# A graph layer and a mixture of experts in one kernel: written-out order for the first tiles, a rearranged order for the rest

### What does this kernel compute?

```python
# x: (8, 1024, 128), adj: (8, 1024, 1024), all float32; HID = 256, 6 experts, top 2, width 128
x = x + gnn(layernorm(x), adj)
x = x + ffn(layernorm(x))

def gnn(x, adj):
    h = (1.0 + eps) * x + einsum('bnm,bmd->bnd', adj, x)
    return relu(h @ W1 + b1) @ W2 + b2

def ffn(f):
    p = softmax(relu(f @ rw1 + rb1) @ rw2 + rb2)
    top_w, top_i = top_k(p, 2)
    weights = softmax(top_w)
    h1 = relu(einsum('bsd,edh->bseh', f, ew1) + eb1)
    h2 = relu(einsum('bseh,ehf->bsef', h1, ew2) + eb2)
    out = einsum('bsef,efo->bseo', h2, ew3) + eb3
    return sum(out[top_i] * weights)
```

### Which lines change?

The first tiles of every engine's stream are written out by hand, and the loop starts at `i = 0` with another order within the turn. `existing` becomes `in_turn`, which also drops a step that was already emitted. Loads are reordered, the gate rows' write and reads are separate steps, the third expert weight has its own semaphore, and VectorE no longer computes `adj_low` for blocks of tile 1. The small buffers of both norms have two halves. TensorE has two more waits. GpSimd's and ScalarE's streams are rearranged in the same way as those shown.

```diff
-        bn1 = sb("bn1", [P, HB, 6])
+        bn1 = sb("bn1", [P, 2, HB, 6])
...
-            return "dve" if n < MB and n % 2 == 1 or MB <= n < 2 * MB and n % 4 == 3 else "pool"
+            return "dve" if n < MB and n % 2 == 1 else "pool"
...
-        def existing(step):
-            def of_tile(t, *rest):
-                if 0 <= t < NT:
-                    step(t, *rest)
+        def in_turn(step):
+            tiles_done = {}
+            def of_tile(t, *which):
+                if t == tiles_done.get(which, 0) and t < NT:
+                    tiles_done[which] = t + 1
+                    step(t, *which)
...
+            def read_gates(t, i):
+                if i == 0:
+                    sp.wait_ge(s_gw, 16 * (t + 1))
                 if t >= 2:
-                    sp.wait_ge(s_h2e, E * (t - 1))
-                for i in range(3):
...
+                    sp.wait_ge(s_h2e, E * (t - 2) + 2 * i + 2)
...
# SyncE, before the loop
-            load_x_perm(0)
-            load_x_perm(1)
-            sp.dma_start(eps_col ...)
-            load_adj(sp, 0, (0, 1))
-            sp.dma_start(W1_raw, W1) ...
-            (biases) load_adj(sp, 1, range(Q)) (W2, rw2, b2, e3, rw1, e1, e2)
-            load_x(0) load_x(1)
+            sp.dma_start(eps_col ...)
+            load_W1()
+            load_x_perm(0)
+            reload_adj(0)
+            load_x_perm(1)
+            reload_adj(1)
+            load_biases()
+            load_rw1()
+            load_x_perm(2)
+            load_x(0)
+            load_weights()
+            load_x_perm(3)
+            load_e3()
+            reload_adj(2)
+            load_x(1)
+            load_e1()
+            load_x_perm(4)
+            load_e2()
+            load_x(2)
+            reload_adj(3)
...
# SyncE, the turn
-            for i in range(-3, NT + 2):
+            for i in range(0, NT + 2):
+                read_gates(i, 1)
+                read_gates(i, 2)
+                load_x(i + 3)
                 load_x_perm(i + 5)
+                reload_adj(i + 4)
                 store_y(i - 2)
-                if i >= 0:
-                    load_x(i + 2)
-                spread_gates(i)
-                if i >= -2:
-                    reload_adj(i + 4)
+                write_gates(i + 1)
+                read_gates(i + 1, 0)
...
# VectorE (the loop before is printed above)
+            ln1_stats(0)
+            ln1_offset(0)
+            ln1_stats(1)
+            transpose_adj(0, 0)
+            transpose_adj(0, 1)
+            transpose_adj(0, 2)
+            ln1_offset(1)
+            transpose_adj(0, 3)
+            transpose_adj(0, 4)
+            adj_low(0, 1)
...
+            adj_low(0, 7)
+            transpose_adj(1, 0)
+            ln1_stats(2)
+            transpose_adj(1, 1)
+            h_lo(0)
...
+            for i in range(0, NT + 1):
+                ln2_offset(i + 1)
+                finish(i - 1)
+                expert_gate(i, 0)
+                expert_gate(i, 1)
+                transpose_adj(i + 2, 7)
+                transpose_adj(i + 3, 0)
+                transpose_adj(i + 3, 1)
+                x_lo(i + 1)
+                h1_low(i, 3)
+                ln1_offset(i + 4)
+                transpose_adj(i + 3, 2)
+                expert_gate(i, 2)
+                expert_gate(i, 3)
+                less_max(i + 1)
+                transpose_adj(i + 3, 3)
+                top_two(i + 1)
+                h_lo(i + 2)
+                h1_low(i, 5)
+                gate_parts(i + 1)
+                expert_gate(i, 4)
+                transpose_adj(i + 3, 4)
+                transpose_adj(i + 3, 5)
+                expert_gate(i, 5)
+                transpose_adj(i + 3, 6)
+                residual(i + 2)
+                h1_low(i + 1, 1)
+                ln2_stats(i + 2)
+                ln1_stats(i + 5)
...
# TensorE: gin1 (c == 0, t >= 1) also waits for s_rh, gates_transposed for s_h1
+            for i in range(0, NT):
+                expert2(i, 2)
                 xn2_transposed(i + 1)
+                expert3(i, 0)
+                expert3(i, 1)
+                aggregate(i + 2, 3)
+                router1(i + 1)
+                expert2(i, 3)
+                aggregate(i + 2, 4)
+                logits(i + 1)
+                expert3(i, 2)
+                aggregate(i + 2, 5)
+                aggregate(i + 2, 6)
+                aggregate(i + 2, 7)
+                expert2(i, 4)
+                expert3(i, 3)
+                expert1(i + 1, 0)
+                gin1(i + 2, 0)
+                gin1(i + 2, 1)
+                expert2(i, 5)
+                expert1(i + 1, 1)
+                gates_transposed(i + 1)
+                gin2(i + 2)
+                expert3(i, 4)
+                expert3(i, 5)
+                expert2(i + 1, 0)
+                expert1(i + 1, 2)
+                expert1(i + 1, 3)
+                expert2(i + 1, 1)
+                expert_biases(i)
+                aggregate(i + 3, 0)
+                aggregate(i + 3, 1)
+                aggregate(i + 3, 2)
+                expert1(i + 1, 4)
+                expert1(i + 1, 5)
```

More of the change, by code:

```diff
@@ L82, in build @@
         x2 = sb("x2", [P, 4, KT, P])
-        bn1 = sb("bn1", [P, HB, 6])
-        mv1 = sb("mv1", [P, HB, 2])
-        ve1, rstd1, off1 = (sb(n, [P, HB]) for n in ("ve1", "rstd1", "off1"))
+        bn1 = sb("bn1", [P, 2, HB, 6])
+        mv1 = sb("mv1", [P, 2, HB, 2])
+        ve1, rstd1, off1 = (sb(n, [P, 2, HB]) for n in ("ve1", "rstd1", "off1"))
         hT_hi, hT_lo = sb("hT_hi", [P, TN], F32R), sb("hT_lo", [P, TN], F32R)
         h1T = sb("h1T", [P, NH, TN])
-        bn2 = sb("bn2", [P, KT, 6])
-        mv2 = sb("mv2", [P, KT, 2])
-        ve2, rstd2, off2 = (sb(n, [P, KT]) for n in ("ve2", "rstd2", "off2"))
+        bn2 = sb("bn2", [P, 2, KT, 6])
+        mv2 = sb("mv2", [P, 2, KT, 2])
+        ve2, rstd2, off2 = (sb(n, [P, 2, KT]) for n in ("ve2", "rstd2", "off2"))
         xn2 = sb("xn2", [P, KT, P])
@@ L121, in build @@
         s_w = sem("weights_in")
+        s_e3 = sem("e3_in")
         s_clear = sem("paddings_cleared")
@@ L242, in _ @@
         def _(sp):
-            @existing
+            @in_turn
             def load_x_perm(t):
@@ L264, in store_y, with write_gates @@
                     .then_inc(s_out[h], 16)
-            @existing
-            def spread_gates(t):
+            @in_turn
+            def write_gates(t):
                 sp.wait_ge(s_gte, t + 1)
                 sp.dma_start(gate_dram[t % 2], gT[3 * E:4 * E, :]).then_inc(s_gw, 16)
-                sp.wait_ge(s_gw, 16 * (t + 1))
+            @in_turn
+            def read_gates(t, i):
+                if i == 0:
+                    sp.wait_ge(s_gw, 16 * (t + 1))
                 if t >= 2:
-                    sp.wait_ge(s_h2e, E * (t - 1))
-                for i in range(3):
-                    rows = gate_dram[t % 2:t % 2 + 1, 2 * i:2 * i + 2, :].rearrange("a e n -> a (e n)")
-                    dst = gate_all[:, t % 2, 2 * i:2 * i + 2, :].rearrange("p e n -> p (e n)")
-                    sp.dma_start(dst, rows.broadcast_to([P, 2 * TN])).then_inc(s_ga[t % 2][i], 16)
+                    sp.wait_ge(s_h2e, E * (t - 2) + 2 * i + 2)
+                rows = gate_dram[t % 2:t % 2 + 1, 2 * i:2 * i + 2, :].rearrange("a e n -> a (e n)")
+                dst = gate_all[:, t % 2, 2 * i:2 * i + 2, :].rearrange("p e n -> p (e n)")
+                sp.dma_start(dst, rows.broadcast_to([P, 2 * TN])).then_inc(s_ga[t % 2][i], 16)
@@ new lines, in reload_adj, with load_biases @@
+            @in_turn
+            def reload_adj(t):
+                if t >= 2:
+                    sp.wait_ge(s_tp, (t - 1) * MB)
+                load_adj(sp, t, (2, 3) if t == 0 else range(Q))
+            def load_biases():
+                sp.wait_ge(s_clear, 4)
+                rows = {name: bias_rows[where, :] for name, (_, where) in cols.items()}
+                for dst, src in ((rows["rb1"][:, 0:RH], rb1.rearrange("(a p) -> a p", a=1)),
+                                 (rows["b1"], b1.rearrange("(c p) -> c p", p=P)),
+                                 (rows["eb1"], eb1), (rows["eb2"], eb2), (rows["eb3"], eb3)):
+                    sp.dma_start(dst, src).then_inc(s_brow, 16)
@@ new lines, in load_weights, with load_W1 @@
+            def load_weights():
+                for dst, src in ((W2_sb[:, :, :], W2.rearrange("(c p) n -> p c n", p=P)),
+                                 (rw2_sb[0:RH, :], rw2),
+                                 (rw2_sb[RH:RH + 1, :], rb2.rearrange("(a n) -> a n", a=1)),
+                                 (b2_row[:, :], b2.rearrange("(a n) -> a n", a=1).broadcast_to([P, P]))):
+                    sp.dma_start(dst, src).then_inc(s_w, 16)
+            def load_W1():
+                sp.dma_start(W1_raw, W1).then_inc(s_wraw[0], 16)
@@ new lines, in load_rw1, with load_e1, load_e2, load_e3 @@
+            def load_rw1():
+                sp.dma_start(rw1_raw[:, 0:RH], rw1).then_inc(s_wraw[1], 16)
```

(290 more changed lines are left out.)

218 lines of the change are left out of this document (61 added, 157 removed).

### Where does the old version spend its time?

How to read it: one execution, slowest core, us unless ns; L and a number is a source line. 1 busy time by engine, 2 the same in 40 slices (tenths; PEclk the granted TensorE clock), 3 DMA queues, 4 the chain that set the end, 5 groups by cost and what they waited for, 6 DMA issues and landing times.

```text
span 497.0 us, 7787 instructions
## 1 busy us (share of the span) xinstructions
PE 432.0 (87%) x2462; PEld 364.4 (73%) x2462; DVE 406.2 (82%) x1117; ACT 317.6 (64%) x613; POOL 326.2 (66%) x277
## 2 busy tenths in 40 slices
PE   0006757999999999999999999999999999999997
PEld 0004636887878787888888787878787877779886
DVE  1209777899999999999999999999999797967563
ACT  1305737877685958676777777695958656565662
POOL 0406796969596877777777959597777765753221
PEclk9999789899999999999999999999999999999999
DMA  9990974887859393939495977959392924040431
GB/s 171 193 226 27 164 139 75 204 137 202 161 169 193 132 208 119 211 89 245 85 246 113 217 146 190 172 165 195 134 208 75 224 77 138 1 149 1 151 127 44
DMA packets 70373, 73.57 MB, mean 148 GB/s; under 512 B 3912, under 2 KB 64092, under 8 KB 70332
## 3 DMA queue, kind: packets, MB, share of 16 engines
q1 hardware_dynamic: 69276, 72.02, 65.6%
q10 hardware_dynamic: 1056, 1.05, 1.1%
HBM read 68.66 MB, written 4.39 MB: 147 GB/s over the span
## 4 chain that ended last, share of the span: by engine, by line
PE 46%; DVE 38%; SPq 6%; issue 6%; POOL 2%; ACT 1%; DMA 1%; DVEq 0%
PE bank L773 11%; PE bank L775 10%; PE bank L774 10%; PE bank L875 8%; DVE h2e L521 6%; DVE adjT L439 5%; DVE pr L550 4%; PE bank L833 3%; DVE bn L494 2%; DVE dm L554 2%; DVE top L558 2%; PE bank L884 2%; DVE h1e_lo L511 2%; DVE hT_lo L475 2%; DVE best_at L556 2%
## 5 line engine op out<-in xcount | busy, mean ns | idle before, releaser
L360 POOL TENSOR_TENSOR adj_lo<-adjT,adj_hi 128x512 fp32r<-128x512 f32 x122 | 165.3, 1375 | 49.5 <-ACT adj_hi L651 49.5
L368 POOL TENSOR_TENSOR h1e_lo<-h1e,h1e_hi 128x512 fp32r<-128x512 f32 x48 | 61.8, 1288 | 67.3 <-ACT h1e L726 67.3
L875 PE MATMUL bank<-e_sb,h2e 128*128 128x128 f32 x768 | 101.3, 278 | 2.6 <-DVE h2e L521 2.6
L875 PEld LDWEIGHTS bank<-e_sb,h2e 128*128 128x128 f32 x768 | 94.6, 191 | 11.6 <-DVE h2e L521 8.4
L651 ACT ACTIVATE adj_hi<-adjT 128x512 fp32r<-128x512 f32 x128 | 79.7, 628 | 33.8 <-DVE adjT L439 32.0
L439 DVE STREAM_TRANSPOSE adjT<-raw 128x512 f32<-128x512 f32 x128 | 85.5, 688 | 2.9 <-POOL adj_lo L360 2.9
L773 PE MATMUL bank<-adj_hi,xn_lo 128*128 128x512 f32 x128 | 56.9, 445 | 26.7 <-POOL adj_lo L360 26.5
L521 DVE SCALAR_TENSOR_TENSOR h2e<-bank,neg_eb,gate_all 128x512 f32<-128x512 f32 x96 | 70.1, 732 | 8.6 <-DMA gate_all<-gate_rows 2.7
L725 ACT ACTIVATE h1e_hi<-bank,bias_cols 128x512 fp32r<-128x512 f32 x96 | 64.7, 674 | 9.3 <-PE bank L775 9.0
L726 ACT ACTIVATE h1e<-bank,bias_cols 128x512 f32<-128x512 f32 x96 | 65.0, 677 | 0.0
L658 ACT ACTIVATE x_perm<-x_perm,off,rstd 128x128 f32<-128x128 f32 x64 | 26.4, 482 | 40.7 <-DVE off L464 40.7
(11 more groups left out here) (113 smaller groups left out, 832.4 us busy)
## 6 DMA issues: line engine op xcount, KB each, us to landing
raw<-adj SPq DMA_DIRECT2D x62, 512.0 KB, 11.7
gate_all<-gate_rows SPq DMA_DIRECT2D x48, 512.0 KB, 5.1
x_perm<-x SPq DMA_DIRECT2D x64, 64.0 KB, 9.2
x<-x SPq DMA_DIRECT2D x16, 256.0 KB, 9.6
y_out<-y SPq DMA_DIRECT2D x16, 256.0 KB, 9.3
raw<-adj ACTq DMA_DIRECT2D x2, 512.0 KB, 6.8
gate_all<-L_ffn_expert_w SPq DMA_DIRECT2D x2, 384.0 KB, 8.0
e_sb<-L_ffn_expert_w SPq DMA_DIRECT2D x1, 384.0 KB
```

Source lines behind the costliest of these rows:

```text
L360: nc.gpsimd.tensor_tensor(adj_lo[:, n % SLOTS, :], adjT[:, n % RING, :], adj_hi[:, n % SLOTS, :].bitcast(F32), ALU.subtract) \
L368: nc.gpsimd.tensor_tensor(h1e_lo[:, e % 2, :], h1e[:, e % 2, :], h1e_hi[:, e % 2, :].bitcast(F32), ALU.subtract).then_inc(s_h1lo["pool"], 1)
L875: last = mm(acc[:, n], h2e[:, e % 2, n], e3_sb[:, e, :], start=(e == 0 and k == 0), stop=False, skip_group_check=True)
```

### How long did it take before?

| what | value |
|---|---|
| time, median of 3 (lowest, highest) | 497.31 us (493.98, 498.35) |
| profiled execution: its own time, its span | 498.78 us, 497.0 us |
| TensorE matmul busy | 432.0 us (87%) |
| VectorE busy | 406.2 us (82%) |
| GpSimd busy | 326.2 us (66%) |
| ScalarE busy | 317.6 us (64%) |
| moved by DMA | 73.57 MB, mean 148 GB/s |

### Faster or slower?

Run time went down by 2.7%.

The changed kernel takes 482.88 us (median of 4 runs, 481.18 to 484.23) against 495.91 us of the kernel before, measured again beside it (median of 4, 493.98 to 498.35). The ratio is 0.9733 with a 95% interval of 0.9672 to 0.9794, so 13.0 us were gained.

A forecast was written before the change was run, and what follows sets the result against it. The prediction took TensorE to bound the steady stretch and the order of VectorE's stream to decide the filling. Its sum was 497.3 - 17 - 3.5 + 1 = 477.8 us, taken as 477, between 466 and 487 us.

The forecast's parts named there:

- The transposes start about 17 us earlier: Filling: tile 0's eight transposes, put behind tile 1's statistics, wait only for the diagonal (20.9 us) instead of 37.97 us.
- It counts in full: Filling: the transposes' start, about 17 us earlier, was all counted as gain, since nothing overlaps that gap in the kernel before.
- The hand-written order takes 2 to 5 us of idling: Filling proper, from 41 us to full load: the hand-written order removes 2 to 5 us of TensorE's idling; 3.5 us counted.
- The repeated order cannot gain much, I put it at zero: Steady part: TensorE idles only 1.6 us per 100, some 5 us; gain put at zero, give or take 6 us.
- The feared way to the other side: Steady part: TensorE waits for VectorE 1.6 us more in each of 15 tiles, 24 us, ending at 501 us; slower 0.04.
- 370.6 / 15 = 24.7 us per tile: Steady stretch of the kernel before: time per tile, taken from y appearing between 122.9 and 493.5 us.
- 1 us back for a wait for tile 2's adjacency: Filling: transfers come compressed, so an earlier start may wait for tile 2's adjacency; 1 us of the gain taken back.
- The drain's idle time: End of the kernel: the drain was said to keep its work, with no gain entered in the sum.
- The filling was put at 19.5 us: Filling in all: 17 us from the earlier transposes and 3.5 us of idling, less 1 us for transfers.

### Why was the prediction right in sum and wrong in three of its terms?

**The cause of the gain.** 13.0 us were gained (495.9 to 482.9). With the new filling and the old repeated order the kernel took 488.7 us, so 7.1 us come from the filling and the remaining 5.8 us go with the repeated order. The filling gained because VectorE no longer stands 16.4 us in front of the statistics of tile 2, whose x was issued at 30.3 us behind the weights. That this wait was the loss is shown by issuing only the x of tiles 2 and 3 earlier, with all compute streams in their old order: 482.3 us, the ratio 0.9752. This gained 13.6 us, nearly twice what the written-out filling brought.

**"The transposes start about 17 us earlier": right.** They start at 20.94 instead of 37.97 us, 17.0 us.

**"It counts in full": wrong, the failed step of the filling.** Only 10.3 us reached TensorE: its first aggregation began at 30.54 instead of 40.84 us. The prediction followed the chain over VectorE and GpSimd and did not ask what else stands at the head of TensorE's own stream. There the biases' transposition waited until 30.33 us, because the new order of the loads puts the biases behind the adjacency of tile 1. In the kernel before they had landed by 18.16 us, behind the x of tiles 0 and 1, the first weight and the adjacency of tile 0, and the wait cost nothing. With that one transposition moved behind tile 0's aggregation, the first aggregation began at 23.44 us and the kernel took 477.4 us, 5.5 us less (four executions of each: 476.5 to 481.9 against 481.2 to 484.2 us). Where only the two x loads were moved and the biases stayed early, the first aggregation gained 14.2 us and the kernel 13.6, so there nearly all of the earlier start counted.

**"The hand-written order takes 2 to 5 us of idling": wrong.** TensorE's idle time up to 100 us fell by 9.6 us, less than the 10.3 us by which it started earlier. In the changed kernel it waited 4.23 us for the second norm and 4.55 us for the gates. Around these gaps, from 50 to 87 us, the granted clock was 0.72 in the mean, a mix of full and half speed (2.4 and 1.2 GHz), and 0.50 from 55 to 65 us and from 75 to 80 us. A matmul of 512 columns started every 0.43 us at half speed and every 0.23 us at full. The Trainium skill, "TensorE: Matmul & The Clock Gate", "Part 1: The HAM clock gate", gives these two speeds for the clock gate and says that idling brings the lower one; by it, a gap in a filling costs more than its own length, and the trace agrees, as the clock was at half speed soon behind both gaps. Whether the change as a whole paid for this is not shown: total busy time was 2.0 us higher in the profiled execution, but that one had the lowest mean clock of its four (0.977, the others 0.982 to 0.988), and with the new filling and the old repeated order total busy time was 2.9 us lower than before.

**"The repeated order cannot gain much, I put it at zero": too low by 5 to 6 us, at the edge of the 6 us allowed.** The trace of the kernel before showed 98.39 us busy of 100 in the steady part, so 1.6 us of idling per 100, some 5 us in all. The new turn removed it almost wholly: 0.3 instead of 5.0 us between 100 and 400 us, 26.25 instead of 26.70 us per tile. TensorE had waited 4.7 us for the gates in 13 turns and 2.6 us for the experts' gated outputs, and waits for neither any more. The feared way to the other side, 1.6 us more waiting per tile, did not come; VectorE's work in that stretch fell from 283.1 to 267.8 us. With the new turn behind the old filling the steady part did the same (1.2 us idle, 26.26 us per tile), yet that kernel took 499.4 us. TensorE idled 3.3 us more ahead of 100 us there, waiting at the joint of the two orders, but its trace does not account for the whole loss. So the 5.8 us hold for the new turn behind the new filling only. How much of them comes from TensorE's order, how much from VectorE's and how much from SyncE's earlier reading of the gate rows was not separated.

**"370.6 / 15 = 24.7 us per tile": a mean, not the period.** The steady tiles are 26.70 us apart; the last ones, with no aggregation left beside them, come faster and pull the mean down. After the change that mean is unchanged (371.0 / 15) though the steady period is shorter, because the last four spacings take 82.3 us in sum instead of 76.5. The gain shows in the whole row instead: the first y comes at 108.0 instead of 122.9 us, the last at 479.0 instead of 493.5.

**Transfers and drain.** The prediction gave 1 us back for a wait for tile 2's adjacency. The changed kernel's trace shows none: up to 110 us GpSimd, which reads each adjacency first, waited for one only twice, 2.72 us for tile 0's and 1.14 us for tile 1's. The drain's idle time fell from 7.2 to 4.8 us, which the prediction had at zero. But the stretch from 400 us on is 97 us long before and 82 us after, and the old turn behind the new filling shows 5.1 us too, so this does not single out the new turn.

**The sum.** Forecast were 477 us and 20 us of gain, measured 482.9 and 13.0. The filling was put at 19.5 us and gave 7.1; the turn at 0 and gave 5.8. That the total stayed inside the range of 466 to 487 us is partly luck: with the filling's gain alone it would have been 488.7 us, outside it, and the turn's unforeseen gain covered a part of the first error.

### What carries over to other kernels?

When a stream has a long wait at its start, first ask why that data is late: here two loads put ahead of the weights brought 13.6 us, about as much as the whole rewriting of five streams (13.0). And when one engine's start is moved forward, read the head of every other engine's stream and the place of its loads in the new queue, since the next wait is there (here 10.3 of 17 us passed on). A wait moved to a later place in an in-order stream, without its load being moved, brought nothing (496.5 against 495.8 us).

### What did the runs show of the hardware?

Loads of a few KB took long behind large ones. The last three bias loads (3 KB each) were issued from 18.55 to 19.49 us, and TensorE was released by them at 30.33 us, while about 195 GB/s flowed in all. The Trainium skill, "DMA: Bandwidth & Descriptors", "Queues, rings and completion order", says that each DMA engine takes the descriptors of one ring in order; the trace agrees, for these loads stand behind 2 MB of adjacency in SyncE's queue (tile 1's), and GpSimd was released by that adjacency at 30.19 us.

Short VectorE instructions took up to 1.3 us by their place in the turn. The median of the router's probability product (128x24) was 1262 ns before and 600 ns after, its least 185 and 183; the difference of the two best (128x4) took 790 ns before and 166 ns after. VectorE's busy time fell by 20 us with the instructions' number nearly unchanged. This goes with the new turn: with the new turn behind the old filling it was 385.0 us, with the old turn behind the new filling 410.4 us, against 406.2 before and 386.1 after. The total times of the probability product, of the difference of the two best and of the picking of the two best experts fell by 25 us together, and the low parts of h1 by 4 us (1060 to 984 ns). Others grew: the second norm's variance term (128x4, one tensor input) went from 474 to 1197 ns in the median. The least, median and greatest duration in the kernel before, then in the changed kernel:

```profile
L550 DVE TENSOR_TENSOR pr<-ex,inv x16: 185/1262/1296, 78.6 to 471.8; 128x24 f32<-128x24 f32 x16
L499 DVE TENSOR_SCALAR ve<-mv x16: 170/474/491, 62.7 to 459.5; 128x4 f32<-128x4 f32 x16
```

```profile
L634 DVE TENSOR_TENSOR pr<-ex,inv x16: 183/600/998, 65.1 to 457.1; 128x24 f32<-128x24 f32 x16
L583 DVE TENSOR_SCALAR ve<-mv x16: 170/1197/1204, 47.7 to 446.0; 128x4 f32<-128x4 f32 x16
```

The Trainium skill, "SBUF — State Buffer", "SBUF: two separate sides", says that VectorE with two SBUF inputs and GpSimd reading SBUF exclude each other for a whole instruction. The long value of the product is close to one GpSimd subtraction (1.29 us for xn_lo in the kernel before), which fits; no run here separated it. What lengthened the variance term, which has one input, is open.
